# Cross attention: the negated maxima written into the score banks ahead of the score products

### What does this kernel compute?

```python
def _L0_xattn_ref(q, kv, Wq, Wk, Wv, Wo, bo):
    ...
    scale = HEAD_DIM ** (-0.5)
    qh = (q @ Wq).reshape(B, N, NUM_HEADS, HEAD_DIM).transpose(0, 2, 1, 3)
    kh = (kv @ Wk).reshape(B, M, NUM_HEADS, HEAD_DIM).transpose(0, 2, 1, 3)
    vh = (kv @ Wv).reshape(B, M, NUM_HEADS, HEAD_DIM).transpose(0, 2, 1, 3)
    scores = jnp.einsum('bhnd,bhmd->bhnm', qh, kh) * scale
    attn = jax.nn.softmax(scores, axis=-1)
    out = jnp.einsum('bhnm,bhmd->bhnd', attn, vh)
    out = out.transpose(0, 2, 1, 3).reshape(B, N, INNER)
    return out @ Wo + bo
```

### Which lines change?

Once a unit, TensorE spreads the negated maxima over the two `X_BANK` banks (`spread_shift`), and VectorE copies both to SBUF (`copy_shift`, `m_all`). For key blocks 2 to 7 ScalarE writes `m_all` into the two score banks (`preload`), and the score products accumulate on it; blocks 0 and 1 keep the shift product. As the spreading uses `X_BANK`, the next unit's maximum step 0 moves behind it and waits for VectorE's copy; step 1 moves to between the weighings of blocks 6 and 7, step 2 stays behind block 7.

```diff
+        def pre_count(unit, kb):
+            return unit * (KB - 2) + kb - 1
...
+            def preload(unit, kb):
+
+                act.wait_ge(mb_ok, unit + 1)
+                act.wait_ge(ex_ok, kb_count(unit, kb - 2))
+                r = S_BANK + 2 * (kb % 2)
+                act.activation(banks[:, r:r + 2].rearrange("p h t -> p (h t)"), m_all[:].rearrange("p h t -> p (h t)"),
+                               ACT.Copy).then_inc(pre_ok, 1)
...
                     for kb in (0, 1):
                         exp_x(unit, kb)
+                    for kb in (2, 3):
+                        preload(unit, kb)
...
                     for kb in (2, 3):
                         exp_x(unit, kb)
+                    for kb in (4, 5):
+                        preload(unit, kb)
...
                     for kb in (4, 5):
                         exp_x(unit, kb)
+                    for kb in (6, 7):
+                        preload(unit, kb)
...
+            def copy_shift(unit):
+                dve.wait_ge(mb_ps, unit * 2 + 2)
+                if not (isinstance(unit, int) and unit == 0):
+                    dve.wait_ge(pre_ok, pre_count(unit - 1, KB - 1))
+                dve.tensor_copy(m_all[:].rearrange("p h t -> p (h t)"),
+                                banks[:, X_BANK:X_BANK + 2].rearrange("p h t -> p (h t)")).then_inc(mb_ok, 1)
...
+                    copy_shift(unit)
                     if not more:
                         inverses(range(4))
                         break
...
-                if not (isinstance(unit, int) and unit == 0 and kb < 2):
+                if kb >= 2:
+                    pe.wait_ge(pre_ok, pre_count(unit, kb))
+                elif not (isinstance(unit, int) and unit == 0):
                     pe.wait_ge(ex_ok, kb_count(unit, kb - 2))
...
-                        pe.matmul(banks[:, S_BANK + 2 * (kb % 2) + h], k[b][rows, keys], q[b][rows, :],
-                                  start=(n == 0), stop=False)
+                        mm = pe.matmul(banks[:, S_BANK + 2 * (kb % 2) + h], k[b][rows, keys], q[b][rows, :],
+                                       start=(n == 0 and kb < 2), stop=(n == 2 and kb >= 2), skip_group_check=(kb >= 2))
+                        if n == 2 and kb >= 2:
+                            mm.then_inc(st_ps, 1)
...
+            def spread_shift(unit):
+
+                pe.wait_ge(m_ok, unit + 1)
+                pe.wait_ge(mx_ok, max_count(unit, 7))
+                for h, rows in enumerate(ROWS):
+                    pe.matmul(banks[:, X_BANK + h], pick[rows, :], m_row[rows, :], start=True, stop=True).then_inc(mb_ps, 1)
...
-                    if more and earlier:
-                        next_max(unit + 1, nb, 0)
                     score(unit, b, 0)
-                    if not earlier:
-                        next_max(unit + 1, nb, 0)
+                    spread_shift(unit)
                     shift(unit, 0)
                     score(unit, b, 1)
                     shift(unit, 1)
                     if more:
-                        next_max(unit + 1, nb, 1)
+                        pe.wait_ge(mb_ok, unit + 1)
+                        max_step(unit + 1, nb, 0)
...
                     if earlier:
                         weigh_x(unit - 1, *before_, 6)
+                    if more:
+                        next_max(unit + 1, nb, 1)
+                    if earlier:
                         weigh_x(unit - 1, *before_, 7)
...
                     for kb in (2, 3):
                         score(unit, b, kb)
-                        shift(unit, kb)
...
                     for kb in (4, 5):
                         score(unit, b, kb)
-                        shift(unit, kb)
...
                     for kb in (6, 7):
                         score(unit, b, kb)
-                        shift(unit, kb)
```

More of the change, by code:

```diff
@@ L170, in mk_decoder @@
         m_row = sx("m_row", [P, T], F32R)
+        m_all = sx("m_all", [P, 2, T], F32)
         pick = sx("pick", [P, P], F32R)
@@ L258, in mk_decoder @@
         st_ps = sem("st_ps")
+        mb_ps = sem("mb_ps")
+        mb_ok = sem("mb_ok")
+        pre_ok = sem("pre_ok")
         ex_ok = sem("ex_ok")
@@ L1674, in score @@
                     for h, rows in enumerate(ROWS):
-                        pe.matmul(banks[:, S_BANK + 2 * (kb % 2) + h], k[b][rows, keys], q[b][rows, :],
-                                  start=(n == 0), stop=False)
+                        mm = pe.matmul(banks[:, S_BANK + 2 * (kb % 2) + h], k[b][rows, keys], q[b][rows, :],
+                                       start=(n == 0 and kb < 2), stop=(n == 2 and kb >= 2), skip_group_check=(kb >= 2))
+                        if n == 2 and kb >= 2:
+                            mm.then_inc(st_ps, 1)
             def shift(unit, kb):
-                if kb == 0:
-                    pe.wait_ge(m_ok, unit + 1)
                 for h, rows in enumerate(ROWS):
```

### What does the profiler show before the change?

One profiled execution on the slowest core, in us unless ns is written; L12 is line 12 of the kernel. 1 busy time (PEld: TensorE's weight loads), 2 busy tenths in 40 slices (PEclk: granted clock), 3 DMA queues, 4 the chain that ended last, 5 costly groups with the idle time before them and its releaser, 6 DMA issues.

```text
span 849.6 us, 14563 instructions
## 1 busy us (share of the span) xinstructions
PE 807.3 (95%) x4912; PEld 538.7 (63%) x4912; DVE 550.8 (65%) x908; ACT 381.5 (45%) x610; POOL 477.7 (56%) x377
## 2 busy tenths in 40 slices
PE   4989897699999999999999999999999999999997
PEld 3746565455555555555555546868888888888885
DVE  5538676767666666667677748975555555555554
ACT  3867565145555455544555456442222332223322
POOL 5244222278888888888888885323434444443430
PEclk9989998799999999999999999999999999999999
DMA  5640002000101010101000001104332332323231
GB/s 193 190 121 27 27 27 74 12 1 25 42 25 40 25 40 25 40 25 40 25 25 25 16 10 41 38 0 137 100 117 107 109 117 99 128 88 130 92 106 50
DMA packets 34722, 54.28 MB, mean 64 GB/s; under 512 B 3776, under 2 KB 22976, under 8 KB 34560
## 3 DMA queue, kind: packets, MB, share of 16 engines
q1 hardware_dynamic: 34688, 53.83, 19.6%
HBM read 44.25 MB, written 9.57 MB: 63 GB/s over the span
## 4 chain that ended last, share of the span: by engine, by line
PE 86%; DVE 7%; ACT 2%; POOL 2%; issue 1%; DMA 1%; DVEq 0%; ACTq 0%; SPq 0%; POOLq 0%
PE banks L1694 14%; PE banks L1991 12%; PE banks L1675 11%; PE banks L1915 10%; PE banks L1992 10%; PE banks L1993 10%; PE banks L1646 5%; PE banks L1683 3%; PE banks L1558 3%; PE banks L1703 2%; DVE nmx L1230 1%; PE banks L1660 1%; PE banks L1531 1%; POOL hl L534 1%; DVE on_l L1304 1%
## 5 line engine op out<-in xcount | busy, mean ns | idle before, releaser
L595 POOL TENSOR_TENSOR acc<-acc,pT 128x1024 f32<-128x1024 f32 x94 | 224.4, 2388 | 22.0 <-POOL acc L595 10.5
L1230 DVE TENSOR_REDUCE nmx<-banks 128x1 f32<-128x512 f32 x256 | 164.4, 686 | 99.4 <-PE banks L1646 99.4
L856 ACT ACTIVATE pT<-banks 128x1024 f32<-128x1024 f32 x128 | 124.8, 1025 | 70.8 <-PE banks L1683 70.8
L650 POOL CAST wf_h<-wf_raw 128x512 fp32r<-128x512 f32 x64 | 47.4, 741 | 167.7 <-PE banks L1915 106.0
L1694 PE MATMUL banks<-pT,v_f 128*64 128x512 f32 x512 | 126.3, 605 | 0.0
L1993 PE MATMUL banks<-nT_h,wf_l 128*128 128x512 f32 x272 | 107.1, 394 | 0.0
L1992 PE MATMUL banks<-nT_l,wf_h 128*128 128x512 f32 x272 | 107.0, 393 | 0.0
L1991 PE MATMUL banks<-nT_h,wf_h 128*128 128x512 f32 x272 | 106.3, 391 | 0.0
L1401 DVE TENSOR_TENSOR hid_l<-hid,hid_h 128x512 fp32r<-128x512 f32 x68 | 66.1, 972 | 45.7 <-ACT hid_h L974 45.7
L974 ACT ACTIVATE hid_h<-hid 128x512 fp32r<-128x512 f32 x68 | 43.1, 634 | 107.2 <-DVE hid L1397 100.7
L1382 DVE TENSOR_TENSOR gc<-c_bc,sg 128x512 f32<-128x512 f32 x62 | 43.2, 697 | 60.0 <-ACT sg L970 60.0
(11 more groups left out here) (237 smaller groups left out, 1518.4 us busy)
## 6 DMA issues: line engine op xcount, KB each, us to landing
c_bc<-comb_dram SPq DMA_DIRECT2D x31, 512.0 KB, 3.9
wf_raw<-wf_dram SPq DMA_DIRECT2D x34, 384.0 KB, 4.3
v_dram<-v_st SPq DMA_DIRECT2D x32, 256.0 KB, 3.5
v_f<-v_dram SPq DMA_DIRECT2D x16, 512.0 KB, 3.3
wraw<-wx_dram SPq DMA_DIRECT2D x8, 320.0 KB, 3.6
x_sb<-x_dram SPq DMA_DIRECT2D x2, 512.0 KB, 4.0
ctxT<-ctxT_dram SPq DMA_DIRECT2D x1, 1024.0 KB, 8.5
out_dram<-y_out SPq DMA_DIRECT2D x4, 256.0 KB, 2.5
```

The lines of the kernel that those rows point to most:

```text
L595: pool.tensor_tensor(dst, left, this, ALU.add).then_inc(add_ok, 1)
L856: act.activation(pT[:, kb].rearrange("p h t -> p (h t)"), banks[:, r:r + 2].rearrange("p h t -> p (h t)"), ACT.Exp).then_inc(ex_ok, 1)
L1230: dve.tensor_reduce(nmx[:, s % QB, h, s // QB:s // QB + 1], banks[:, bank + h], AX.X, ALU.max, negate=True)\
```

### How fast was the old version?

| | |
|---|---|
| median of 3 runs | 850.92 us (850.11 to 852.31) |
| profiled execution: its time, its span | 851.44 us, 849.6 us |
| TensorE (PE) busy over the span | 807.3 us, 95% |
| VectorE (DVE), ScalarE (ACT), GpSimd (POOL) busy | 550.8, 381.5, 477.7 us |
| mean granted TensorE clock | 0.981 |
| shift products, L1683 | 256, 393 ns each as recorded |
| one unit, from first maximum step to the next unit's | 302.05 to 324.41 us |

### Faster or slower?

The edit cost 3.0% of the run time.

The changed kernel takes 876.19 us (median, 875.83 to 876.53) against 850.51 us in the same session: a ratio of 1.0296, 95% interval 1.0283 to 1.0308. It is slower, as forecast, but by 25.7 us where 8 were forecast, and outside the range.

What follows compares the result with a forecast made beforehand. TensorE was taken to set the time in the cross attention; 1.6 us of waits against 1.06 saved gave +0.55 us in each of 15 units and -1 in the last, so 858.5 us, range 850 to 867.

Steps and rivals of the forecast that it cites:

- The direction: Whole kernel: slower by over 0.3%, chance 0.75; within 0.3% 0.12, faster by over 0.3% 0.13.
- the sum of the waits: TensorE in the cross attention: waits of about 1.6 us a unit against 1.06 us of work saved.
- Work saved: TensorE, each unit: six shift pairs go (1.4 us), one spreading pair comes (0.34 us), 1.06 us less work.
- wait at steps 3, 5 and 7: Maximum steps 2-3, 4-5 and 6-7 lie 1.74 us apart; TensorE stalls 0.1 to 0.2 us each.
- 0.3 us at the query projection: The query projection waits for the 0.68 us key copy behind VectorE's reduces, a stall of about 0.3 us.
- Step 0 behind the copy: Maximum step 0 waits for VectorE's new 1.2 us copy of both banks behind the spreading, stall about 0.25 us.
- Step 2 behind step 1: Only one weighing (0.93 us) and 0.34 us lie between maximum steps 1 and 2, stall about 0.55 us.
- The last unit was to gain 1 us: The last of 16 units has no maximum steps, so it was forecast at -1 us.
- the preloads fit into ScalarE's idle time: ScalarE's six preloads a unit, about 1 us each, were to fit into its idle time.
- The way out that the forecast named: Shorter VectorE-TensorE hand-overs halve the waits to 0.8 us a unit, giving about 846 us; faster by over 0.3%: chance 0.13.

### Why the prediction fell short

The direction was right, and in the steady units so was the mechanism: six of eight shift products leave TensorE, and waiting for VectorE more than eats them. The step that failed is the sum of the waits. Forecast were 1.6 us of waits a unit against 1.06 us of work saved, so +0.55 us a unit; the starts show 2.6 us of waits and restarts, and a unit grew by 1.57 us, from 22.37 to 23.94. The first and the last two units lost more than their terms as well. The kernel took 876.19 us against 850.51, which is 25.7 us more, three times the forecast 8, and lies above the range of 850 to 867. Of the 18 us missed, 13 are in the thirteen steady units (all of the 16 but the first and the last two) and 5 in the other three.

The main cause is the hand-over of the one pair of maximum banks between TensorE and VectorE. The new spreading passes through those banks, VectorE has to copy them out, and the eight maximum steps of the next unit, which use the same banks in turn, are pushed together behind it. Spreading, copy and new order without any preload, all eight shifts kept, made a unit 24.23 us long, against 22.37 before, and the kernel 879.79 us. All preloads with the spreading in the first unit alone (its maxima then stand in for those of the later units in blocks 2 to 7), the old order, and ScalarE's key copy ahead of the preloads made a unit 22.00 us, the same as six shifts taken out with nothing in their place. So the new hand-over costs about 1.9 us a unit, and the preloads in themselves nothing in the steady units. Halving the elements that VectorE reduces, with all else of the change kept, brought the unit from 23.94 to 22.40 us and the kernel to 845.25: 1.54 of the 2.6 us hang on the length of the reduces, and the rest is the wait for the copy, which stayed, and restarts.

Point by point:

- *Work saved.* A shift pair was priced at 0.23 us from start to start and six at 1.4 us a unit; that work did go. But taking those six out and adding nothing made a unit 22.00 us, only 0.37 shorter: behind the shifts lay the turn of the maximum banks (write, reduce, release), 1.91 us from one maximum step to the next. The forecast of 0.1 to 0.2 us of wait at steps 3, 5 and 7 was right (1.91 less 1.74 us of work), as was 0.3 us at the query projection (0.60 us from step 7 to it, 0.33 before).
- *Step 0 behind the copy: the term most mis-sized.* Forecast was a stall of 0.25 us. Measured: 0.67 us from the spreading to the copy's start, 1.22 us of copy, 0.24 us from its end to step 0, together 2.13 us, where 1.49 us of other work lies between: a stall of 0.64. The copy's length was right. A stall of 0.25 leaves about 0.54 us for the two hand-overs together (1.49 plus 0.25 less the forecast copy of 1.2); they took 0.91.
- *Step 2 behind step 1.* Forecast 0.55 us, though the forecast's own terms (a turn of 1.85 to 1.9 us less 0.93 and 0.34 of work) leave 0.58 to 0.63. Measured: 1.92 us from step to step, which leaves 0.65. Of this, 0.56 lies between the weighing and step 2, and 0.09 between step 1 and the weighing; the latter is counted in the next point.
- *Left out of the sum.* Restarting after a wait, and changing the shape of the product (a maximum step is a product of 64 rows by 128 columns, a weighing one of 128 by 64). A maximum step that had waited, or that stands between two weighings, holds up a following product of another shape by 0.42 to 0.44 us in place of 0.32 to 0.34; step 2, which waited too, is followed by products of its own shape after 0.33. The first scores of a unit now carry a change of shape and a short wait (0.83 us in place of 0.70). Over the unit this is about 0.6 us. The changes of shape agree with the Trainium skill, "TensorEngine Tiling (Array Packing)", section "Tiling Modes": changing the tiling mode drains TensorE. Here a step between two weighings cost 0.1 us on either side.
- *The ends.* The first unit was taken as one like the others, and lost 2.71 us in place of 1.57. It has no weighings of an earlier unit, so steps 0, 1 and 2 follow each other at 1.86 and 1.91 us and TensorE waits. Behind these waits its granted clock falls to 0.50 (1.2 GHz) for 2.8 us, where the kernel before has 1.00, and from step 2 to step 3 it takes 3.15 us in place of the steady units' 1.91: some 1.2 us, an estimate from these two distances. That the waits bring the lower clock was not tested. The unit ahead of the last lost 1.24 us. The last unit was to gain 1 us; from the last copy of the maxima's row to the output projection it lost 1.03. The forecast that the preloads fit into ScalarE's idle time fails there: ScalarE is busy in all 10 us from 530 to 540 with exponentials, preloads and copies of the output, and TensorE waits 1.36 us for a preload:

```profile
539.22 0.50 PE L1706 MATMUL banks<-q_h,k_h 64*128 64x512 f32 x2 [1.36 <-ACT banks L871]
```

The way out that the forecast named, waits of half the size, did not occur: a unit's waits and restarts came to 2.6 us (1.57 lost plus 1.06 of work saved) where 1.6 had been forecast.

The steps could be moved apart, and that took the kernel from 876.19 to 858.93 us and the unit to 22.55 us. It did not reach the time before: some steps then stand between weighings and pay for the change of shape, two of them are still 1.91 us apart, and the first and last units keep their loss. Whether another order of both engines would make the change pay was not tried.

### What carries over to other kernels?

Work that is taken off a saturated engine is worth only the distance to the next limit; find it by the turn of each shared buffer: here write, reduce and release took 1.91 us, and the shifts that left were what had filled it. A new use of a buffer that is already handed back and forth is priced by its whole turn and by the steps it pushes together, with some 0.1 us for each restart or change of shape. When copies are put into an engine's queue, look at what stands behind them: two preloads of 1 us ahead of a key copy cost 0.7 us a unit through two other engines.

### What did the runs show of the hardware that was not expected?

- The release differs by what waits. From the end of VectorE's reduces to the maximum step 0.06 us passed (319.46 to 319.52), from the end of its copy to step 0 0.24 us (315.02 to 315.26). Step 0 has three waits in a row, the other steps one or two, and it waits for a copy and not for a reduce; which of these is the reason was not tested. The Trainium skill, "Perfetto Trace Analysis", section "Per-instruction lifecycle: what the profiler-reported window actually captures", describes that a VectorE instruction's profiled end lies ahead of the moment at which the other engines see its semaphore; both numbers agree with such a gap.
- TensorE's busy share hides short waits: 18.98 of 20 us busy, while the starts show about 2.6 us of waits and restarts in each unit of 23.94.
- The granted clock can fall in the middle of the work. In unit 0 of the changed kernel TensorE was busy for 0.31 of the 1.70 us ahead of 175.7 us, and the clock was then 0.50 up to 178.5 us; the kernel before was busy in all of that time and stayed at 1.00.
